# Filling matmuls ahead of the transposed scores, a reordered front and separate banks in the gated stage

**Profiler page.** How to read it: one execution, slowest core, us unless ns; L and a number is a source line. 1 busy time by engine, 2 the same in 40 slices (tenths; PEclk the granted TensorE clock), 3 DMA queues, 4 the chain that set the end, 5 groups by cost and what they waited for, 6 DMA issues and landing times.

```text
span 268.8 us, 6175 instructions
## 1 busy us (share of the span) xinstructions
PE 218.7 (81%) x2542; PEld 114.1 (42%) x2542; DVE 154.6 (58%) x304; ACT 126.6 (47%) x236; POOL 64.5 (24%) x161
## 2 busy tenths in 40 slices
PE   0143999799997359797888997889999999999993
PEld 0121445436364113344252554344555556566671
DVE  2678965735312376646758029575422387787784
ACT  1058356554544565465252433095655674433430
POOL 6067600000000034777900000022000013333321
PEclk9999999959655555799597555599999999999985
DMA  7701900000000000000000000028000000000000
GB/s 179 174 0 40 226 9 5 1 2 5 0 2 0 0 2 0 2 5 2 0 4 1 2 0 0 2 49 176 6 2 0 0 2 0 9 12 10 7 4 26
DMA packets 3040, 6.50 MB, mean 24 GB/s; under 512 B 1397, under 2 KB 1781, under 8 KB 2917
## 3 DMA queue, kind: packets, MB, share of 16 engines
q1 hardware_dynamic: 2149, 3.69, 6.2%
q0 software_dynamic: 480, 1.43, 2.2%
q10 hardware_dynamic: 384, 1.00, 1.5%
HBM read 4.16 MB, written 0.40 MB: 17 GB/s over the span
## 4 chain that ended last, share of the span: by engine, by line
PE 61%; DVE 20%; ACT 8%; DMA 4%; issue 4%; SPq 1%; POOL 1%; ACTq 0%; DVEq 0%; POOLq 0%
PE ps L1532 10%; PE ps L1549 8%; PE ps L1424 4%; PE ps L1343 4%; PE ps L1323 4%; PE ps L1386 4%; PE ps L1401 4%; PE ps L1297 3%; DMA x<-x_win 3%; DVE mx L953 3%; PE ps L1307 3%; PE ps L1333 3%; PE ps L1366 3%; PE ps L1371 2%; DVE qs L909 2%
## 5 line engine op out<-in xcount | busy, mean ns | idle before, releaser
L953 DVE TENSOR_REDUCE mx<-ps 128x16 f32<-128x784 f32 (+2 forms) x16 | 16.5, 1029 | 23.7 <-PE ps L1307 23.7
L673 ACT ACTIVATE pr<-ps 128x784 f32<-128x784 f32 (+2 forms) x16 | 13.9, 870 | 20.1 <-PE ps L1343 19.0
L603 POOL TENSOR_TENSOR pr<-pr 128x448 f32<-128x448 f32 x7 | 7.9, 1131 | 60.6 <-ACT pr L825 60.6
L578 POOL TENSOR_TENSOR ust_g<-x,ust_g 32x448 f16<-32x448 f32 x4 | 4.1, 1024 | 69.9 <-ACT ust_g L730 69.9
L981 DVE TENSOR_TENSOR on<-ps,rec 128x196 f32<-128x196 f32 (+2 forms) x16 | 6.0, 374 | 23.9 <-ACT rec L688 23.9
L645 ACT CAST q_hi<-ps 128x392 f16<-128x392 f32 (+1 forms) x30 | 14.0, 511 | 10.2 <-PE ps L1269 9.9
L1008 DVE STREAM_TRANSPOSE x<-u 96x448 f32<-96x448 f32 (+4 forms) x12 | 13.7, 1153 | 4.8 <-ACT u L722 4.4
L818 ACT ACTIVATE pt<-ps,p 128x448 f32<-128x448 f32 x14 | 8.9, 634 | 16.0 <-PE ps L1549 16.0
L1549 PE MATMUL ps<-vm_buf,wglu_hi 128*128 128x448 f16 x56 | 15.1, 352 | 0.0
L808 ACT ACTIVATE pt<-ps,ybias 128x448 f32<-128x448 f32 x14 | 8.9, 639 | 10.8 <-PE ps L1532 10.8
L1532 PE MATMUL ps<-u4hi,gw_hi 128*128 128x448 f16 x56 | 12.9, 352 | 1.3 <-DMA u4hi<-ust_s 1.3
(11 more groups left out here) (232 smaller groups left out, 524.6 us busy)
## 6 DMA issues: line engine op xcount, KB each, us to landing
xr<-x SPq DMA_DIRECT2D x3, 392.0 KB, 5.6
x<-x_win SPq DMA_DIRECT2D x4, 196.0 KB, 6.3
u4hi<-ust_s SPq DMA_DIRECT2D x8, 84.0 KB, 2.4
wglu<-w_glu POOLq DMA_DIRECT2D x1, 512.0 KB, 6.2
x<-x_win ACTq DMA_DIRECT2D x2, 196.0 KB, 6.9
out<-u SPq DMA_DIRECT2D x7, 56.0 KB, 1.6
u4lo<-ust_s POOLq DMA_DIRECT2D x4, 84.0 KB, 2.6
u4lo<-ust_s SPq DMA_DIRECT2D x4, 84.0 KB, 2.8
```

What stands on the lines that cost most here:

```text
L673: nc.scalar.activation(dst[:, :, 0:cw], ps[0:np_, 2:4, 0:cw], ACT.Exp).then_inc(s_exp[k], 1)
L953: nc.vector.tensor_reduce(m[:, :, 0:n], ps[0:np_, 0:2, 0:cw].rearrange("p h (j m) -> p h j m", m=T), AX.X, ALU.max).then_inc(s_mx[k], 1)
```

**Timings so far.**

| | us |
|---|---|
| median of 2 runs | 270.05 (269.69 to 270.41) |
| profiled execution, its own time | 270.76 |
| its span in the trace | 268.8 |
| busy: TensorE matmuls (PE) | 218.7 (81%) |
| busy: VectorE (DVE) | 154.6 (58%) |
| busy: ScalarE (ACT) | 126.6 (47%) |
| busy: GpSimd (POOL) | 64.5 (24%) |

**Reference program.**

```python
x = x + grid_block(window_block(group_norm(x)))        # L0
x = x + s4d(group_norm(x))                             # L1

# one attention block, on 7x7 windows (b) or an 8x8 grid (g); 4 heads of 8 channels
attn = softmax(einsum('bhnd,bhmd->bhnm', q, k) * hd ** 0.5 + bias)
net  = layernorm((attn @ v) @ proj_w.T + proj_b + x) * g + b
net  = (net @ fc1_w.T + fc1_b) @ fc2_w.T + fc2_b + net

# s4d, on 3136 tokens of 32 channels, width 256
h = u @ W_enc + b_enc
y = gelu(causal_conv(h, K, 16 taps) + D * h)           # K from dt, A, C
g = y @ W_glu + b_glu
h = layernorm(h + g[..., :256] * sigmoid(g[..., 256:]))
out = h @ W_dec + b_dec
```

**Patch.** A tile of zeros, 128 x 512 in float16, is multiplied by itself into bank 3 as a fill, whose result nothing reads. Two fills stand ahead of the bias of each of the 16 transposed score units, after the wait for the exponential of the unit before. Others stand where TensorE waits: 40 at the start, 15 at the turn from stage b to stage g, 4 and 2 around the first scores of either stage, and between the last projection, variance and spread of either stage; the 24 ahead of the convolution now use the same tile. In the front, GpSimd computes the angles of the taps ahead of the group norm's root, ScalarE takes their sine there and not at the turn between the stages, VectorE folds the weights after the group norm, and the first values come before the fifth query. In the gated stage the decoded chunk and the chunk turned back have banks of their own, GpSimd takes half of the residual's low parts from VectorE, and the order on VectorE and TensorE alters; the last chunk's sums of squares are accumulated by TensorE, without the addition on GpSimd.

```diff
+        fill = sb("fill", [128, 512], F16)
...
+            uses = [("v", 0)] + [("q", i) for i in range(4, 8)]
...
-            return ps[:, 4 + i % 4, :] if i < 8 else ring_bank(k, ("q", i))
+            return ps[:, 4 + i, :] if i < 4 else ring_bank(k, ("q", i))
...
-            return ps[0:TT, 6 + n % 2, 0:TPC * ZC].rearrange("p (t c) -> p t c", c=ZC)
+            bank = 6 if n < NCH - 1 else GATE[0]
+            return ps[0:TT, bank, 0:TPC * ZC].rearrange("p (t c) -> p t c", c=ZC)
 
...
+        def squares(n):
+
+            return decoded(n)[:, :, 2 * ZH] if n < NCH - 1 else ps[0:TT, VALUE[0], 0:TPC]
+
+        BACK = 7
...
-            pool.wait_ge(s_gn, 3)
-            nc.gpsimd.tensor_tensor(gr[:, 0, 0:1], mv[:, 0, 1:2], neghalf[0:96, 0:1], ALU.pow).then_inc(s_gnr, 1)
-            pool.wait_ge(s_gnr, 1)
...
             mul(pair(term(3)), pair(s4("a_imag")), dt_b)
...
-
             ts(arg[:, 0:8], term(3), 0.5)
...
             nc.gpsimd.tensor_scalar(arg[:, :], arg[:, :], 3.1415925, -3.1415925, ALU.min,
                                     ALU.max).then_inc(s_angles, 1)
+
+            pool.wait_ge(s_gn, 3)
+            nc.gpsimd.tensor_tensor(gr[:, 0, 0:1], mv[:, 0, 1:2], neghalf[0:96, 0:1], ALU.pow).then_inc(s_gnr, 1)
+            pool.wait_ge(s_gnr, 1)
+            mul(pair(term(2)), pair(term(1)), dt_b)
...
             window_lo(3)
+            tap_terms()
+            tap_powers((0, 1, 2, 3))
             for r in range(3, 7):
                 grid_lo(r)
-            tap_terms()
-            tap_powers((0, 1, 2, 3))
             tap_weights()
...
+            def residual_lo(n):
+
+                pool.wait_ge(s_rhi, 2 * n + 1)
+                if n >= 2:
+                    pool.wait_ge(s_z, n - 1)
+                nc.gpsimd.tensor_tensor(rr_lo[n % 2][0], rr[n % 2][0], rr_hi[n % 2][0],
+                                        ALU.subtract).then_inc(s_rlop, 1)
+
             def add_squares(n):
                 pool.wait_ge(s_rq, 2 * n + 2)
                 nc.gpsimd.tensor_tensor(rsq[n % 2][0], rsq[n % 2][0], rsq[n % 2][1], ALU.add).then_inc(s_r2, 1)
-                pool.wait_ge(s_r2, n + 1)
-
-            add_squares(0)
-            for n in range(NCH):
-                if n + 1 < NCH:
-                    add_squares(n + 1)
+
+            def token_power(n):
                 pool.wait_ge(s_t1, 4 * n + 4)
+                if n >= 2:
+                    pool.wait_ge(s_zt, n - 1)
                 nc.gpsimd.tensor_tensor(rs1[:, n % 2, :], veps1[:, n % 2, :], neghalf[0:TT, 0:TPC],
                                         ALU.pow).then_inc(s_rs1, 1)
-                pool.wait_ge(s_rs1, n + 1)
+
+            for n in range(NCH):
+                residual_lo(n)
+                if 1 <= n < NCH - 1:
+                    token_power(n - 1)
+                if n < NCH - 1:
+                    add_squares(n)
+            token_power(NCH - 2)
+            token_power(NCH - 1)
 
...
+            nc.scalar.preload_act_table_set("trig_and_small")
+            act.wait_ge(s_angles, 1)
+            nc.scalar.activation(sc[:, :], arg[:, :], ACT.Sin).then_inc(s_act, 1)
+            nc.scalar.preload_act_table_set("natural_log_exp_and_others")
...
                     window_hi(0)
                     window_hi(1)
+                    for i in range(4):
+                        qk_hi("b", i)
                     window_f32(1)
+                    value_out("b", 0)
+                    for i in range(4, 8):
+                        qk_hi("b", i)
+                    for c in (2, 3):
+                        window_hi(c)
+                        window_f32(c)
                 else:
                     for r in range(3):
                         grid_hi(r)
-                for i in range(8):
-                    if k == "b" and i == 4:
-                        for c in (2, 3):
-                            window_hi(c)
-                            window_f32(c)
-                    if k == "g" and i % 2 == 0 and i >= 2:
-                        grid_hi(2 + i // 2)
-                    qk_hi(k, i)
-                if k == "g":
-                    grid_hi(6)
-                value_out(k, 0)
+                    for i in range(4):
+                        qk_hi("g", i)
+                        if i % 2:
+                            grid_hi(3 + i // 2)
+                    value_out("g", 0)
+                    for i in range(4, 8):
+                        qk_hi("g", i)
+                        if i % 2:
+                            grid_hi(3 + i // 2)
...
-                    act.wait_ge(s_angles, 1)
-                    nc.scalar.activation(sc[:, :], arg[:, :], ACT.Sin).then_inc(s_act, 1)
-                    nc.scalar.preload_act_table_set("natural_log_exp_and_others")
...
-                    fold("b")
-                    fold_constant("b")
...
+            nc.vector.memset(fill[:, :], 0.0).then_inc(s_fill, 1)
             split_weights("b")
...
                 if k == "b":
+                    window_f32(0)
+                    fold("b")
                     window_lo(0)
+                    fold_constant("b")
+                    attention_constants()
                     split_bias("b")
-                    attention_constants()
-                    window_lo(1)
                 else:
                     for r in range(3):
                         grid_lo(r)
                 for i in range(4):
                     qk_split(k, i)
+                if k == "b":
+                    attention_tiles()
                 row_max(k, 0, 0)
-                for i in range(4, 6):
-                    qk_split(k, i)
+                if k == "b":
+                    window_lo(1)
                 row_max(k, 0, 1)
                 spread_max(k, 0)
-                for i in range(6, 8):
+                for i in range(4, 8):
                     qk_split(k, i)
                 if k == "b":
                     window_lo(2)
...
+                gated_residual(n, 0)
                 if n >= 2:
                     output(n - 2)
-                if n >= 1:
+                if 1 <= n < last:
+                    token_stats(n - 1)
+                gated_residual(n, 1)
+                if 1 <= n < last:
                     token_scale(n - 1)
-            token_stats(NCH - 1)
-            output(NCH - 2)
-            token_scale(NCH - 1)
-            output(NCH - 1)
+                residual_lo(n)
+            token_stats(last - 1)
+            token_stats(last)
+            token_scale(last - 1)
+            output(last - 1)
+            token_scale(last)
+            output(last)
...
+                keep_running(2)
...
-                                     start=True, stop=True)
+                    nc.tensor.matmul(ps[:, 3, :], fill[:, 0:128], fill[:, :], start=True, stop=True)
...
+            pe.wait_ge(s_fill, 1)
+            keep_running(30)
             fold("b")
+            keep_running(4)
             fold_constant("b")
+            keep_running(6)
             for k in "bg":
                 n = geometry(k)[2]
                 pe.wait_ge(s_ws[k], 3)
+                if k == "g":
+                    pe.wait_ge(s_ffo, 7)
+                    keep_running(6)
+                    pe.wait_ge(s_img["b"], 4)
+                    keep_running(6)
+                    pe.wait_ge(s_uhi["g"], 1)
+                    keep_running(3)
                 for i in range(4):
                     qk(k, i)
+                keep_running(4)
                 scores(k, 0, 0)
-                for i in range(4, 6):
+                values(k, 0)
+                keep_running(2)
+                scores(k, 0, 1)
+                for i in range(4, 8):
                     qk(k, i)
-                scores(k, 0, 1)
-                for i in range(6, 8):
-                    qk(k, i)
-                values(k, 0)
...
+                keep_running(4)
                 project(k, 3)
+                keep_running(5)
                 variance(k, 3)
+                keep_running(4)
                 spread_rstd(k, 3)
+                keep_running(3)
                 for r in rows_of(k, 3):
...
+            def mean_square(n, a):
+                for q in range(TPC):
+                    tok = slice(q * TT, (q + 1) * TT)
+                    ins = nc.tensor.matmul(squares(n)[:, q:q + 1], rsq[n % 2][a][:, tok], const("mean256")[:, 0:1],
+                                           start=(n < last or (a == 0 and q == 0)), stop=(n < last or a == 1),
+                                           skip_group_check=True)
+                return ins
+
             def decode(n):
-                pe.wait_ge(s_rlo, 2 * n + 2)
-                if n >= 2:
-                    pe.wait_ge(s_zt, n - 1)
+                if n == last:
+                    pe.wait_ge(s_sg, 2 * n + 1)
+                    pe.wait_ge(s_ag, 2 * n + 1)
+                    pe.wait_ge(s_rq, 2 * n + 1)
+                    mean_square(n, 0)
+                pe.wait_ge(s_rlop, n + 1)
```

(189 more changed lines are left out.)

3 lines of the change are left out of this document (removed).

**Forecast.** TensorE was taken to bound the kernel, with 61% of the chain that ended last. 270 + 7 - 14 - 2.5 - 1.5 - 3.5 gave about 255.5; with 1 us for overrunning fills, 256.5 us, range 247 to 267.

**Outcome.** New time over old: 1.039, so slower.

The changed kernel took 283.33 us (median of 11 runs, 279.4 to 289.7), the kernel before in the same series 273.31 us (10 runs, 269.7 to 276.4): a ratio of 1.039 (95% interval 1.032 to 1.047). The profiled execution has a span of 282.3 us against 268.8. Executions of one kernel spread by up to five per cent, the longer ones mostly at a lower mean granted clock (the changed kernel: 279.4 us at 0.846, 289.7 us at 0.811), so the traces are compared stretch by stretch. Medians are over all executions and ratios over the faster ones of both kernels, so that a ratio is not the quotient of two medians, and the traces of the changed kernel, of the kernel before with the unit fills and of the one with no new fill and the old order are of slower executions.

A forecast was written before the change was run, and what follows sets the result against it.

The forecast's parts named there:

- a higher clock worth -14 us: In the attention, fills that hold the higher clock speed up some 45 of about 80 half-speed us: -14 us.
- a variance group of 0.78 and 1.50 us: The same group on the chain at 61 and 85 us, read as column-bound work almost doubling at the lower clock.
- The cost of the unit fills, +7 us: In the 16 transposed score units, 32 fills of about 0.22 us at full clock on TensorE's path: +7 us.
- The prediction's own way to slower: Fills don't hold the clock and cost 0.43 us each: +14 against -7.5 us, near 276 us; slower had chance 0.06.
- The front, -1.5 us: Before the attention, the fold out of the normalisation and the first queries earlier: -1.5 us.
- The turn, -2.5 us: Between the stages, the sine (1.28 us) and the table load after it leave: -2.5 us.
- The allowance for fills that overrun their pauses: Fills in the pauses mostly take idle time; 1 us added to the sum for those that overrun.
- The gated stage, -3.5 us: Own banks give about 0.3 us in each of five chunks; the 1.14 us addition leaves the end: together -3.5 us.
- the 80 that the prediction read from the page: The page's clock row read as about 80 us at or near half speed, the base of the clock gain.

**Why the prediction was wrong.**

It said 256.5 us (247 to 267) against 270, faster with a chance of 0.78. The kernel became 3.9% slower. The main cause of the measured outcome is twofold: the two fills ahead of each transposed score unit (the unit fills) add their own time and raise the clock little or not at all where they stand, and the new order of the first queries delays the first exponential of both attention stages. In the traces the 16 units took 97.3 us instead of 88.2 (first to eighth exponential of both stages), and 90.3 without the unit fills; the ways to the first exponentials (in stage b from the start, in stage g from the first query) took together 47.7 us instead of 41.3, and 41.6 with the old order put back. With both undone, the fills in the pauses kept, the kernel took 0.988 of the time before (0.980 to 0.996). With only one of them undone it stayed slower: 1.028 with the old order and all fills (1.020 to 1.035), 1.038 with the new order and no unit fills (1.024 to 1.051). Which of the two is larger is not settled: by the ratios the unit fills are worth 4.0% in the old order (1.028 against 0.988, in one series), but only about 0.2% in the new one (1.039 against 1.038, in different series), while the traces give them 6 to 7 us in either order. Two of the 9.1 us in the units are there without any new fill too (89.9 us), and their cause stays open.

**The step that failed: a higher clock worth -14 us.** The prediction said that the fills, if they held the clock, would speed up 45 us of matmul time, and it took that for likely. Over the units of stage b and stage g (first to eighth exponential of each) the granted clock was 0.75 and 0.80 with the unit fills and 0.74 and 0.79 without them. In stage g of the kernel before it was 0.80 as well:

```profile
106.25:151.33 45.08, 39.05 (x660) 17.00 (x658) 26.01 (x45) 20.25 (x40) 22.73 (x76) 0.80 0.01 3
```

With the old order it was 0.80 and 0.81 with the unit fills and 0.75 without, and even there the units took 4.3 and 1.9 us longer with them. These are single traces. Over all executions, an estimate from their spans and mean granted clocks gives on average 92 us at the lower level with the unit fills (12 executions) and 98 us without them (4) in the new order, and 89 us either way (6 and 6) in the old one. Where the clock did rise was between the eighth exponential of stage b and the first query of stage g, where other fills stand. The window of that stretch, before and after:

```profile
73.75:95.54 21.79, 13.51 (x121) 7.94 (x122) 5.95 (x10) 10.90 (x21) 0.00 (x0) 0.50 0.00 1
```

```profile
80.83:99.98 19.15, 17.53 (x151) 7.94 (x152) 6.88 (x11) 8.22 (x18) 0.00 (x0) 0.91 0.00 1
```

The clock went from 0.50 to 0.91 and the stretch shortened by only 2.6 us, the sine's departure included: this is a chain of short steps between TensorE, ScalarE and VectorE, and the fills themselves fill part of it. The changed kernel without any new fill, and without the unit fills alone, in the same stretch:

```profile
75.52:93.93 18.41, 11.24 (x120) 6.14 (x121) 5.95 (x10) 8.07 (x18) 0.00 (x0) 0.64 0.00 1
```

```profile
76.68:98.49 21.81, 20.66 (x152) 9.95 (x152) 6.23 (x10) 8.26 (x18) 0.00 (x0) 0.70 0.00 1
```

It is shortest without fills, at 0.64, so in these traces the fills there did not pay either. From 12 us to the convolution the clock records give 85 us at the lower level in the changed kernel, and about 115 in the kernel before (its first 42 us judged by the durations of matmuls, as told at the end). Of the 30 us less, 18 lie in this stretch and none in the units, which have 43.5 us against 40.5. So the clock rose mostly where TensorE waits, and not where it works.

The prediction also read from a variance group of 0.78 and 1.50 us that work bound by columns almost doubles at the lower clock. That group's matmuls have two columns each; its weight loads, 0.76 and 1.40 us, are what doubled.

**The cost of the unit fills, +7 us, came out, in part by luck.** The prediction took 32 fills of 0.22 us at full clock, all on TensorE's path. In the changed kernel's trace the pairs take 0.60 to 1.06 us, 14.5 us together, and about half of that fell where TensorE would have waited: the units are 7.0 us longer with the new order and 6.1 with the old. With the unit fills alone, the kernel before took 1.034 of its time (1.008 to 1.061). The prediction's own way to slower, that the fills do not hold the clock, is what happened in the units; it ended near 276 us, short of 283, because the new order stood in it as a gain. Slower had a chance of 0.06, which was too small, for no row showed that a fill holds a clock in such a stretch, and one spoke against it: in the kernel before TensorE was busy for 9.5 of the 10 us from 70 to 80 us and stayed at 0.50.

```profile
70.00:80.00 10.00, 9.54 (x136) 5.30 (x136) 1.04 (x3) 4.39 (x10) 0.00 (x0) 0.50 0.01 2
```

**The front, -1.5 us, was wrong in sign.** It was to gain by the fold leaving the normalisation and by earlier first queries. The fold does leave the normalisation, and the first query's split on VectorE starts 1.1 us earlier (20.94 us against 22.05). But the first exponential of stage b starts at 34.34 us instead of 30.63. The timeline of the changed kernel (start, duration, what, and in brackets the wait ahead of it):

```profile
28.49 1.04 PE L1315 MATMUL ps<-ust_b,wst_b 96*128 96x392 f16 x2 [1.93 <-DVE qs L936]
...
30.08 1.04 ACT L655 ACTIVATE ust_b<-x,gr 96x784 f16<-96x784 f32 x1
...
31.14 1.04 ACT L660 ACTIVATE u<-x,gr 32x784 f32<-32x784 f32 x1
...
31.44 0.85 PE L1390 MATMUL ps<-mxe,negsel 64*49 64x392 f16 x4
32.21 1.04 ACT L655 ACTIVATE ust_b<-x,gr 96x784 f16<-96x784 f32 x1
...
33.27 1.04 ACT L660 ACTIVATE u<-x,gr 32x784 f32<-32x784 f32 x1
...
34.34 0.82 ACT L699 ACTIVATE pr<-ps 128x784 f32<-128x784 f32 x1
```

The kernel before:

```profile
29.67 0.85 PE L1343 MATMUL ps<-mxe,negsel 64*49 64x392 f16 x4
...
30.63 0.82 ACT L673 ACTIVATE pr<-ps 128x784 f32<-128x784 f32 x1 [1.34 <-PE ps L1343]
```

Two things are to be seen. Queries five to eight now share two banks that VectorE frees only after both row maxima, so TensorE waits 1.93 us for a split. And ScalarE's last four window steps, 4.2 us together, stand ahead of the exponential: its scores end at about 32.3 us, and the exponential starts as the fourth step ends. Before, the scores ended at 30.5 us and ScalarE waited 1.34 us for them, so of the 3.7 us the scores account for some 1.8 and ScalarE for 1.9. In stage g the first reason alone is at work, and from the first query to the first exponential it takes 13.3 us instead of 10.7; with the old order put back it is 11.0. The fills of the front add to this: without any new fill the first exponentials of the two stages take 46.2 us, not 47.7.

**The turn, -2.5 us, was taken back by a fill.** The sine and its table were to leave the turn between the stages. From the start of the last feed-forward of stage b to the first query of stage g it takes 5.3 us without any new fill, 6.9 in the kernel before and 7.2 in the changed one: the 15 fills there hold TensorE to 100 us, and the query stands behind them. Fills in a pause are free only if they end before it does. The fills in the tail of stage g cost likewise: from the eighth exponential to the convolution it takes 29.0 us instead of 27.2, and without them 26.7 with the new order and 27.2 with the old. The allowance for fills that overrun their pauses was 1 us.

**The gated stage, -3.5 us, was right in its chunks and too large at the end.** Separate banks were to give 1.5 us over the chunks and the addition's departure 2 us at the end. From its first product to the end the stage takes 55.8 us instead of 57.7. From the first product to those of the last chunk it takes 42.05 us instead of 43.70; no run put the banks back alone. The end gained only 0.3 us (11.4 instead of 11.7): the addition is gone, but the scaling and turning back of the chunk before the last now stand on the chain ahead of the last chunk's:

```profile
276.47 0.30 DVE zt L1228
...
276.82 0.94 PE ps L1655 x4
...
278.39 0.28 DVE zt L1228
```

**What to carry to other kernels.**

A filling matmul on the critical path costs its time for certain (here 6 to 7 us for 32, after what fell into waits), while the clock it may bring has to be shown by the granted clock of that very stretch, with and without it, and in more than one execution. Ask of a higher clock where TensorE works and where it waits; only the first gives much time back. And when the order of one engine's front is changed, look at what the other engines, each in its own order, now have ahead of the first step that the pipeline waits for.

**What was not expected of the hardware.**

A clock digit of 9 at the start of the page is not a measured clock. In the kernel before, PEclk reads 1.00 up to 50 us, but the same pair of bias matmuls takes 0.83 us at 40.8 us and 0.52 us at 44.4 us:

```profile
40.00:50.00 10.00, 8.53 (x238) 4.61 (x228) 6.40 (x16) 6.24 (x14) 0.00 (x0) 1.00 0.02 3
```

```profile
40.82 0.83 PE L1323 MATMUL ps<-sel,bt_b 128*128 128x392 f16 x2
...
44.41 0.52 PE L1323 MATMUL ps<-sel,bt_b 128*128 128x392 f16 x2
```

The trace holds no clock record before about 42 us (that of the changed kernel begins at 6.6 us), and PEclk counts what has no record as full clock; by the durations TensorE ran at its lower level, 1.2 GHz, up to there. So the kernel before spent some 115 us at it between 12 and 176 us, not the 80 that the prediction read from the page. In the Trainium skill, the page "TensorE: Matmul & The Clock Gate", Part 1, section "What's actually happening", says that the throttled level is the default and that activity releases it. The trace agrees as to the start: the first two matmuls, at 12.14 us, take 0.63 us together, and 0.40 us in the changed kernel, where fills stand ahead of them. Why the level stayed low up to 42 us, with TensorE busy for 12.6 of the 13 us from 27 to 40 us, no run here shows.

VectorE can be held up by GpSimd. With the tap weights earlier, GpSimd's split of the gate weights falls into stage g's first group, and VectorE's step there takes 1.94 us instead of 0.69, on the chain:

```profile
118.50 2.13 POOL L558 TENSOR_TENSOR wglu_lo<-wglu,wglu_hi 128x1024 f16<-128x1024 f32 x1
...
119.24 1.94 DVE L996 TENSOR_TENSOR mxe<-mxt,mask 128x512 f16<-128x512 f32 x1
```

The Trainium skill's page "SBUF — State Buffer", section "SBUF: two separate sides", says that a VectorE operation with two SBUF inputs and a GpSimd operation that reads SBUF lock each other out of a shared port pair for a whole instruction. The trace agrees: GpSimd's instruction starts first and ends at 120.63 us, and VectorE's step ends 0.55 us later, not much less than the 0.69 us that the step takes alone. In the traces of three other kernels the same step meets the same split and ends 0.54 or 0.55 us after that.
